# A projection stage in four slots a chunk, with the router's columns behind the values

## The diff under test

The weights' tile gets 8 more columns, and the router's weights lie behind the 512 columns of the values. The values and the logits of 128 rows are made together, as two halves of 260 columns each in a PSUM bank of its own. The group for the router alone, the transposes of its logits and ScalarE's eviction of them are gone; the bias is added by VectorE from the copied rows. A chunk is worked in four equal slots: a pair of queries or keys, then the two halves for 128 rows. ScalarE copies two halves of 260 columns a slot in place of one tile of 512, between its two roundings of the rotated parts, and stores 128 rows of values a slot in place of 512 a chunk. The transposes for the next chunk move from the first two pairs to the second and third slot. The statistics of a chunk are made in the last slot two chunks ahead, in place of the start of the chunk before.

```diff
-        w = [sb(f"w_part{n}", [P, KD, OC], f32r) for n in range(2)]
-        rw = [sb(f"rw_part{n}", [P, KD, E], f32r) for n in range(2)]
-        rb_sb = sb("rb_sb", [E, 1], f32)
+        w = [sb(f"w_part{n}", [P, KD, OC + E], f32r) for n in range(2)]
+        rw = [w[n][:, :, OC:OC + E] for n in range(2)]
+        rb_sb = sb("rb_sb", [P, E], f32)
...
-        v_sb = sb("v_sb", [P, TPC, D], f32)
-        lt = sb("logitsT", [E, 2, CH], f32)
+        v_sb = sb("v_sb", [P, TPC, D + E], f32)
         tp = [ps(f"transposed{n}") for n in range(2)]
         qkp = [ps(f"qk_half{n}") for n in range(4)]
-        vp = [ps(f"v_psum{n}") for n in range(2)]
+        vp = [ps(f"v_half{n}") for n in range(2)]
...
+        HALF = (D + E) // 2
...
             normalise(0, 0, 0, first=True)
             for k in range(KD):
                 low_part(0, 0, k)
+            statistics(1, 0, 1)
             with dve.Fori(0, B) as b:
                 for c, j, b1, j1 in chunks(b):
-                    statistics(c + 1, b1, j1)
                     normalise(c + 1, b1, j1)
-                    dve.wait_ge(qk_full, c * 2 * NPAIR + UP)
                     cs, sn = cos_sb[:, j * CH:(j + 1) * CH], sin_sb[:, j * CH:(j + 1) * CH]
                     for r in range(NPAIR):
                         q, m = c * NPAIR + r, r % 2
                         dve.wait_ge(rots, (q - 1 if r else q) * 2 + UP)
                         for h, factors in ((0, (cs, sn)), (1, (sn, cs))):
                             dve.wait_ge(qk_full, q * 2 + h + 1 + UP)
                             for half in range(2):
                                 nc.vector.tensor_tensor(prod[:, m, h, half, :], qkp[2 * m + h][:, :],
                                                         factors[half], ALU.mult).then_inc(prods, 1)
-                            if 2 * r + h < KD:
-                                low_part(c + 1, j1, 2 * r + h)
+                            if 0 <= 2 * (r - 1) + h < KD:
+                                low_part(c + 1, j1, 2 * (r - 1) + h)
                         if r:
                             rotated_low(c, r - 1)
-                        if r == 1:
-                            dve.wait_ge(rt_full, 2 * c + 2 + UP)
-                            nc.vector.tensor_copy(logits[:, bass.ds(c * TPC, TPC), :],
-                                                  vp[0][:, 0:TPC * E].rearrange("p (t e) -> p t e", e=E)).then_inc(lg_cp, 1)
+                        if r == NPAIR - 1:
+                            statistics(c + 2, b + (j + 2) // CPB, (j + 2) % CPB)
                     rotated_low(c, NPAIR - 1)
+                    dve.wait_ge(v_cp, (c + 1) * 2 * TPC + UP)
+                    bias = rb_sb[:, :].rearrange("p (o e) -> p o e", o=1).to_broadcast([P, TPC, E])
+                    nc.vector.tensor_tensor(logits[:, bass.ds(c * TPC, TPC), :], v_sb[:, :, D:D + E], bias,
+                                            ALU.add).then_inc(lg_cp, 1)
         @block.gpsimd
         def _(pool):
...
             with act.Fori(0, B) as b:
                 for c, j, b1, j1 in chunks(b):
-                    act.wait_ge(v_out, c * 16 + UP)
-                    for t in range(TPC):
-                        act.wait_ge(v_full, c * TPC + t + 1 + UP)
-                        nc.scalar.activation(v_sb[:, t, :], vp[t % 2][:, :], ACT.Copy).then_inc(v_cp, 1)
-                        if t == 1:
-                            deviation(c + 1, j1)
-                    act.wait_ge(v_cp, (c + 1) * TPC + UP)
-                    act.dma_start(rows(v_d, c), v_sb[:, :, :]).then_inc(v_out, 16)
-                    act.wait_ge(rt_full, 2 * c + 1 + UP)
-                    nc.scalar.activation(lt[:, j % 2, :], vp[0][0:E, :], ACT.Identity, bias=rb_sb[:, 0:1])\
-                        .then_inc(lt_cp, 1)
-                    store_rows(c + 1, j1)
-                    act.wait_ge(qk_full, c * 2 * NPAIR + UP)
-                    for k in range(KD - 1):
-                        high_part(c + 1, j1, k)
+                    deviation(c + 1, j1)
+                    act.wait_ge(lg_cp, c + UP)
                     for r in range(NPAIR):
                         q, m = c * NPAIR + r, r % 2
-                        act.wait_ge(qk_out[m], (c * 2 + r // 2) * 64 + UP)
                         for h in range(2):
+                            if 0 <= 2 * (r - 1) + h < KD:
+                                high_part(c + 1, j1, 2 * (r - 1) + h)
+                        for h in range(2):
+                            if h == 0:
+                                act.wait_ge(v_out[r], c * 16 + UP)
+                            act.wait_ge(v_full, (c * TPC + r) * 2 + h + 1 + UP)
+                            nc.scalar.activation(v_sb[:, r, h * HALF:(h + 1) * HALF], vp[h][:, 0:HALF],
+                                                 ACT.Copy).then_inc(v_cp, 1)
+                            if h == 0:
+                                act.wait_ge(qk_out[m], (c * 2 + r // 2) * 64 + UP)
                             rotated(c, r, h)
+                        act.wait_ge(v_cp, (c * TPC + r + 1) * 2 + UP)
+                        act.dma_start(v_d[bass.ds(c * CH + r * P, P), :], v_sb[:, r, 0:D]).then_inc(v_out[r], 16)
                         if r == 0:
-                            high_part(c + 1, j1, KD - 1)
-            act.wait_ge(v_out, NCH * 16 + UP)
+                            store_rows(c + 1, j1)
+            for t in range(TPC):
+                act.wait_ge(v_out[t], NCH * 16 + UP)
             for m in range(2):
                 act.wait_ge(xn_out[m], (NCH // 2 + (m == 0)) * 16 + UP)
...
                     n = j % 2
                     pe.wait_ge(t_lo, (c + 1) * KD + UP)
-                    pe.wait_ge(lg_cp, c + UP)
-                    for t in range(TPC):
-                        pe.wait_ge(v_cp, c * TPC + max(0, t - 1) + UP)
-                        for m, (k, (a, w2)) in enumerate([(k, p) for k in range(KD) for p in PASSES]):
-                            last = nc.tensor.matmul(vp[t % 2][:, :], xT[n][a][:, k, t * P:(t + 1) * P],
-                                                    w[w2][:, k, 2 * D:3 * D], start=m == 0, stop=m == 3 * KD - 1)
-                        last.then_inc(v_full, 1)
-                    pe.wait_ge(v_cp, c * TPC + TPC - 1 + UP)
-                    for m, (k, (a, w2)) in enumerate([(k, p) for k in range(KD) for p in PASSES]):
-                        last = nc.tensor.matmul(vp[0][0:E, :], rw[w2][:, k, :], xT[n][a][:, k, :],
-                                                start=m == 0, stop=m == 3 * KD - 1)
-                    last.then_inc(rt_full, 1)
                     for r in range(NPAIR):
                         for h in range(2):
...
                                 last = nc.tensor.matmul(qkp[2 * (r % 2) + h][:, :], w[w2][:, k, col:col + P],
                                                         xT[n][a][:, k, :], start=m == 0, stop=m == 3 * KD - 1)
                             last.then_inc(qk_full, 1)
-                            if (r, h) == (0, 1):
-                                pe.wait_ge(lt_cp, c + 1 + UP)
-                                pe.sem_inc(passed, 1)
-                                for u in range(TPC):
-                                    last = nc.tensor.transpose(vp[0][:, u * E:(u + 1) * E],
-                                                               lt[:, n, u * P:(u + 1) * P], ident_sb[0:E, 0:E])
-                                last.then_inc(rt_full, 1)
-                            if 2 * r + h < KD:
-                                turn(c + 1, j1, 2 * r + h)
+                            if 0 <= 2 * (r - 1) + h < KD:
+                                turn(c + 1, j1, 2 * (r - 1) + h)
+                        for half in range(2):
+                            pe.wait_ge(v_cp, c * 2 * TPC + max(0, 2 * r + half - 1) + UP)
+                            col = 2 * D + half * HALF
+                            for m, (k, (a, w2)) in enumerate([(k, p) for k in range(KD) for p in PASSES]):
+                                last = nc.tensor.matmul(vp[half][:, 0:HALF], xT[n][a][:, k, r * P:(r + 1) * P],
+                                                        w[w2][:, k, col:col + HALF], start=m == 0,
+                                                        stop=m == 3 * KD - 1)
+                            last.then_inc(v_full, 1)
-        "rb": arr(L0_ffn_router_b).reshape(E, 1),
+        "rb": np.tile(arr(L0_ffn_router_b).reshape(1, E), (P, 1)),
```

More of the change, by code:

```diff
@@ L189, in _ @@
                     act.wait_ge(w_in[k], 16)
-                    nc.scalar.activation(w[0][:, k, :], wraw[:, k, :], ACT.Copy).then_inc(high, 1)
+                    nc.scalar.activation(w[0][:, k, 0:OC], wraw[:, k, :], ACT.Copy).then_inc(high, 1)
             @block.vector
@@ L195, in _ @@
                     dve.wait_ge(high, k + 1)
-                    nc.vector.tensor_tensor(w[1][:, k, :], wraw[:, k, :], w[0][:, k, :].bitcast(f32),
```

(9 more changed lines are left out.)

## What the kernel has to compute

```python
xn = _layernorm(x, axis=-1)
s = _L0_attn_ref(xn, L0_attn_W_qkv, L0_attn_W_out)
g = _silu(_L0_ffn_ref(xn, L0_ffn_router_w, L0_ffn_router_b, ...))
x = x + s * g

# in _L0_attn_ref
qkv = jnp.einsum('bti,oi->bto', x, W_qkv)
q, k, v = ...
q = _apply_rope(q, cos_sin)
k = _apply_rope(k, cos_sin)

# in _L0_ffn_ref
router_logits = x_flat @ router_w + router_b
topk_weights, topk_indices = jax.lax.top_k(router_logits, k=TOP_K)
```

## Baseline

| | |
|---|---|
| time before, median of 3 runs | 4445.66 us (4444.78 to 4447.04) |
| the profiled execution | 4442.8 us, span 4441.1 us |
| granted TensorE clock, mean of the span | 0.981 |
| TensorE busy over the span | 4273.4 us (96%) |
| 316.67 to 357.08 us (one chunk): busy TensorE, VectorE, ScalarE, GpSimd | 38.80, 21.12, 9.81, 15.29 us of 40.41 |
| the same stretch: granted clock, DMA rate | 1.00, 181 GB/s |

### Its profile

One profiled execution on the slowest core, in us unless ns is written; L12 is line 12 of the kernel. 1 busy time (PEld: TensorE's weight loads), 2 busy tenths in 40 slices (PEclk: granted clock), 3 DMA queues, 4 the chain that ended last, 5 costly groups with the idle time before them and its releaser, 6 DMA issues. The chain is left out here.

```text
span 4441.1 us, 94604 instructions
## 1 busy us (share of the span) xinstructions
PE 4273.4 (96%) x26716; PEld 2827.3 (64%) x26716; DVE 2945.6 (66%) x5386; ACT 2340.1 (53%) x4728; POOL 2392.1 (54%) x2516
## 2 busy tenths in 40 slices
PE   7999994999999999999999999989999999999898
PEld 5777773555555555545545455459999999999633
DVE  4555557777677777767777777637666676767465
ACT  2222220555555555555555555567777777777311
POOL 2334332788878888878888788751111111111454
PEclk9999995999999999999999999989999999999999
DMA  4555555243323434314434224248888888888797
GB/s 173 197 172 181 183 192 131 73 104 94 94 65 83 101 94 103 87 55 102 99 94 102 68 72 103 68 135 246 245 246 246 246 246 246 246 246 246 225 346 274
DMA packets 419083, 702.41 MB, mean 158 GB/s; under 512 B 40720, under 2 KB 146320, under 8 KB 412432
## 3 DMA queue, kind: packets, MB, share of 16 engines
q1 hardware_dynamic: 346768, 522.41, 42.3%
q0 software_dynamic: 26880, 88.10, 6.2%
q10 hardware_dynamic: 45184, 88.61, 5.4%
HBM read 487.71 MB, written 210.24 MB: 157 GB/s over the span
## 5 line engine op out<-in xcount | busy, mean ns | idle before, releaser
L1051 DVE TENSOR_REDUCE attend_piece_max<-attend_s_psum 128x1 f32<-128x512 f32 (+3 forms) x2560 | 1432.4, 603 | 533.5 <-PE attend_s_psum L1137 519.4
L1109 ACT ACTIVATE attend_probsT<-attend_t_psum 128x512 f32<-128x512 f32 (+3 forms) x2560 | 1237.1, 536 | 968.2 <-PE attend_t_psum L1160 924.3
L1000 POOL TENSOR_TENSOR attend_prob_sums<-attend_probsT 128x512 f32<-128x512 f32 (+1 forms) x1024 | 1211.3, 1212 | 393.8 <-ACT attend_probsT L1109 393.0
L1137 PE MATMUL attend_s_psum<-attend_operands_k_rows,attend_operands_q_rows 96*128 96x512 f32 (+3 forms) x2560 | 1038.1, 409 | 1.2 <-DVE attend_piece_max L1051 1.2
L1160 PE MATMUL attend_t_psum<-attend_operands_q_rows,attend_operands_k_rows 98*128 98x512 f32 (+3 forms) x2560 | 1014.0, 407 | 4.6 <-ACT attend_probsT L1109 2.7
L1343 POOL TENSOR_TENSOR experts_hidden_part<-experts_hidden,experts_hidden_part 128x256 fp32r<-128x256 f32 x284 | 218.8, 770 | 998.6 <-ACT experts_hidden_part L1400 998.6
L1311 DVE TENSOR_TENSOR experts_weights_part<-experts_raw,experts_weights_part 128x512 fp32r<-128x512 f32 x852 | 582.6, 722 | 121.0 <-ACT experts_weights_part L1306 114.3
L1160 PEld LDWEIGHTS attend_t_psum<-attend_operands_q_rows,attend_operands_k_rows 98*128 98x128 f32 x2560 | 498.6, 196 | 180.5 <-ACT attend_probsT L1109 104.2
L1170 PE MATMUL attend_o_psum<-attend_probsT,attend_operands_v_blocks 128*32 128x512 f32 (+3 forms) x5120 | 603.4, 543 | 3.6 <-ACT attend_o_sum L1115 3.4
L1137 PEld LDWEIGHTS attend_s_psum<-attend_operands_k_rows,attend_operands_q_rows 96*128 96x128 f32 x2560 | 508.4, 199 | 126.8 <-DVE attend_piece_max L1051 69.9
L1306 ACT ACTIVATE experts_weights_part<-experts_raw 128x512 fp32r<-128x512 f32 x852 | 492.3, 618 | 0.0
(11 more groups left out here) (133 smaller groups left out, 4164.3 us busy)
## 6 DMA issues: line engine op xcount, KB each, us to landing
experts_raw<-in_wg SPq DMA_DIRECT2D x71, 1024.0 KB, 5.2
experts_raw<-in_wu SPq DMA_DIRECT2D x71, 1024.0 KB, 5.2
experts_raw<-in_wd SPq DMA_DIRECT2D x71, 1024.0 KB, 7.8
attend_operands_k_rows<-kT_parts SPq DMA_DIRECT2D x48, 1024.0 KB, 14.2
attend_operands_q_rows<-qT_parts SPq DMA_DIRECT2D x192, 256.0 KB, 5.1
experts_x_rows<-sorted_rows SPq DMA_DIRECT2D x284, 128.0 KB, 7.3
expert_rows<-experts_y_rows ACTq DMA_DIRECT2D x71, 512.0 KB, 6.3
qT_parts<-project_rotated_part SPq DMA_DIRECT2D x128, 256.0 KB
```

What stands on the lines that cost most here:

```text
L1000: nc.gpsimd.tensor_tensor(dst, first, pt[:, b % PR, 0:w], ALU.add).then_inc(added, 1)
L1051: nc.vector.tensor_reduce(mx[:, s, h, t, piece:piece + 1], s_ps[i % SU][:, 0:w], AX, ALU.max).then_inc(s_used, 1)
L1109: nc.scalar.activation(pt[:, i % PR, 0:w], t_ps[i % TR][:, 0:w], ACT.Exp, scale=SCALE)\
L1137: last = nc.tensor.matmul(dst[:, 0:w], qt[c][0:KQ, h, t * P:(t + 1) * P], kt[par][0:KQ, h, piece * CH:piece * CH + w], start=piece < c, st ...
```

## A guess before measuring

TensorE was taken to bound the projection: 24.2 + 11.7 = 35.9 us a chunk, 4.3 us less, 68 us over 16 chunks, plus 1 or 2 us from the drain, giving 4376 us (range 4362 to 4394 us).

## On the chip

The edit saved 1.7% of the run time.

| | before | after |
|---|---|---|
| time, median of 3 runs | 4445.66 us | 4373.18 us (4366.53 to 4374.59) |
| ratio, with 95% interval | | 0.9833 (0.9813 to 0.9852) |
| the profiled execution's span | 4441.1 us | 4371.5 us |
| TensorE busy over the span | 4273.4 us | 4217.6 us |
| granted clock, mean of the span | 0.981 | 0.981 |

The kernel became 72 us faster by the medians, 69.6 us by the two spans. The next stage starts 69.7 us earlier, and from there to the end both spans run 3746.2 us. So the whole difference is in the projection.

A forecast was written before the change was run, and what follows sets the result against it.

The forecast's parts named there:

- TensorE is the bound and has no slack: Projection: TensorE sets the pace at 40.20 us a chunk, its only gap the 1.37 us wait for ScalarE's copy.
- eight groups of 260 columns take 11.7 us: Projection's values: 1.46 us for each group of 12 matmuls, estimated from 1.44 us for 256 columns in the experts' stage.
- pairs and transposes take 24.2 us without the turning of the logits: Rest of a projection chunk on TensorE: 24.58 us before, with 0.41 us for turning the logits to go.
- 16 chunks of 4.3 us give 68 us: Whole projection: each chunk falls to 35.9 us, 4.3 us less, and nearly all of the 68 us reaches the end.
- the drain would be 1 to 2 us shorter: End of the projection: 1 or 2 us more gained, as the last pair's products end before the last values.
- ScalarE's copies, now in the middle of its order, would not hold a value half's PSUM bank: Projection slots: if the bank were held 1.4 us a slot, chunk 41.5 us, kernel about 4467 us; slower had chance 0.05.
- the statistics in the last slot delay that pair's low part, but cost nothing: Last slot of a projection chunk: the low part comes later, but has a whole slot before its buffer is wanted.

## Review

### Why the prediction was right, and which of its terms were off

The main cause of the 72 us: TensorE sets the pace of the projection, and within a chunk it got less to do and nothing to wait for. A chunk went from 40.20 to 35.51 us with no idle time of TensorE inside it. Of these 4.69 us, the router's own group is the largest part: put back alone, it made the chunk 2.80 us longer and the kernel 46.3 us slower (4419.51 against 4373.18 us).

- That TensorE is the bound and has no slack: held. The group put back cost its full 2.79 us in each chunk. With 8 output partitions it takes as long as a group of the same 512 columns with 128 output partitions (2.77 us from 333.12 to 335.89). The Trainium skill, "TensorE: Matmul & The Clock Gate", section "Step-by-step: what each phase is for", says that a matmul's throughput goes by the columns streamed through alone; the two groups agree with that. Eight columns behind 512 cost almost nothing: a slot's two halves took 2.92 us on average, and a value group before took 2.86 us (half of 364.21 to 369.92). Eight weights under 512 streamed columns cost a whole group.
- That eight groups of 260 columns take 11.7 us, worked out from the pace of 256 columns in another stage: held, 11.69 us (2.96, 2.97, 2.88 and 2.88 us in the four slots). The values with their wait had taken 12.84 us (15.62 us from 357.08 to 372.70, less 2.78 us for the router). This is 1.15 us a chunk: the 1.37 us that TensorE no longer waits for ScalarE's copy, less 0.22 us.
- That pairs and transposes take 24.2 us without the turning of the logits: off by 0.4 us. They took 23.82 us (35.51 less 11.69), so 0.76 us went and not the 0.41 us of the turning's own row; where the other 0.35 us lay, no run shows. With 2.78 and 1.15 us that gives the 4.69 us.
- That 16 chunks of 4.3 us give 68 us: the sum came out, in part by luck, and two of its terms did not. An undisturbed chunk gained 4.69 us, which would be 75 us; TensorE's part of the stage shrank by 67.4 us only (645.1 to 577.7 us). The step missed that the loop's returns, which showed no gap before, now cost time: three gaps (2.05, 1.79 and 1.65 us from the end of the halves' pace to the next start) and slower pairs behind them (1.9 us together, nearly all of it one pair at a granted clock of 0.76), 7.4 us in all. That is about as much as 16 chunks gained beyond the forecast (0.39 us each, 6.2 us), and so the two misses hid each other. With a hint on the return of this one loop the gaps were gone, TensorE's last pair came 7.6 us earlier and the kernel took 4366.26 us.
- That the drain would be 1 to 2 us shorter, as the last pair ends before the last values: held, a little undersized, 2.5 us. From TensorE's last matmul to the next stage it took 14.6 us, and 17.1 us before; from the end of the last pair it took 17.6 us, and 17.2 us before.
- That ScalarE's copies, now in the middle of its order, would not hold a value half's PSUM bank: held, with room. In one slot the second half was copied from 361.91 us, and TensorE wanted its bank at about 367.2 us (365.75 plus one half of 1.44 us). The slots are what makes this room. With the same 260-column halves run at the head of the chunk and the pairs back to back, the kernel took 4477.63 us: ScalarE stood before a store, TensorE waited 4.8 us a chunk for a bank, and then ran the next halves at a lower clock. So the router's columns behind the values are no gain by themselves; with that order they leave the kernel slower than it was.
- That the statistics in the last slot delay that pair's low part, but cost nothing: the second held, and the delay did not show. The low part waited 0.55 us for ScalarE's rounding, which a store had held for 2.04 us, and not for the statistics. Their place also brought nothing that the runs tell from the noise: put back to the head of the chunk, with the slots kept, the chunk was again 35.51 us and the kernel took 4377.92 us (4369.63 to 4381.17). What it gives is room: the normalised rows are ready 5.1 us before the transposes, in place of 0.5 us.

ScalarE's timeline with VectorE's in the kernel after, across the start of a chunk at 360.18 us, shows the room of the last two points:

```profile
361.37 0.63 ACT L390 ACTIVATE project_rotated_part<-project_rotated 128x512 fp32r<-128x512 f32 x1 [2.04 <-DMA qT_parts<-project_rotated_part]
361.91 0.37 ACT L411 ACTIVATE project_v_sb<-project_v_half 128x260 f32<-128x260 f32 x1
...
362.86 1.12 DVE L319 TENSOR_TENSOR project_rotated_part<-project_rotated,project_rotated_part 128x512 fp32r<-128x512 f32 x1 [0.55 <-ACT project_rotated_part L390]
...
364.39 1.92 DVE L305 TENSOR_SCALAR project_xn<-project_xin,project_mv,project_rstd 128x512 f32<-128x512 f32 x4 [0.23 <-DVE project_rstd L298]
...
367.39 0.39 ACT L411 ACTIVATE project_v_sb<-project_v_half 128x260 f32<-128x260 f32 x1 [4.19 <-PE project_v_half L463]
```

ScalarE rounds the rotated part, copies the second half and is done with it 4.9 us before TensorE needs the bank (361.91 + 0.37 against 367.2). VectorE's low part at 362.86 us, the one behind the statistics, started when the second rounding was done (0.55 us of waiting), and the normalised rows at 364.39 us end at 366.31 us, with the transposes at 371.40 us. The next copy, at 367.39 us, waited 4.19 us for TensorE.

### What to carry to other kernels

On the engine that sets the pace, count streamed columns: a small product of the same rows as a large one belongs behind the large one's columns, not in a group of its own. But look at the PSUM banks first: smaller groups fill two banks sooner, and the engine that empties them must come round as often; spread the groups over the work of the others, or the wait grows (here from 1.4 to 4.8 us a chunk) and the clock falls with it. A sum of terms can come out right while a larger gain and a new cost cancel, so read an undisturbed chunk and the whole stage both.

### What was not expected of the hardware

The return of a loop cost TensorE 1.5 to 1.9 us of idle time in the kernel after, at all three returns, while before the values' matmuls followed the pairs at the same returns with no gap (at 156.61, 316.67 and 477.54 us). The hint on the return took the gaps away. The lines of the queue for instructions show what went with them (packets, MB, share of the engines' span; the kernel before, the kernel after, the kernel after with the hint):

```profile
q8 instruction: 150, 2.46, 0.2%
q8 instruction: 178, 2.92, 0.3%
q8 instruction: 151, 2.47, 0.2%
```

In the kernel after, each of the loop's four iterations has 8 or 9 of these packets. In the kernel before the first two iterations have 4 and 2 and the others none; with the hint the first has 6 and the others none. The hint changes TensorE's loop alone, so the packets that it removed are instructions of that loop, fetched once more in each iteration. The Trainium skill, "Runtime: NRT & Kernel Launch", section "Instruction fetch mechanics", says that a taken branch to a target outside the window that is held forces a fetch before execution can go on; the gaps and packets, both gone with the hint, agree with that.

The fetch does not always show as a gap. With the value halves at the head of the chunk, and no hint, the iterations had 8 or 9 packets too, and TensorE went on at the returns with no idle time (at 199.56, 369.57 and 539.95 us). There two pairs of 512 columns stand ahead of the return, where the kernel after has two halves of 260 columns. That the longer work ahead covers the fetch is likely, and not shown, as what stands behind the return differs as well. Why the loop of before was not fetched again is open too.

The clock fell behind some short gaps and not behind others. In the kernel after it was 0.76 for the pair behind the 1.89 us gap, and 1.00 behind those of 1.62 and 1.49 us, where the pairs took 5.67 and 5.66 us. The kernel before had such a fall as well: behind the one wait of 2.12 us, at 81.83 us, two value groups took 7.26 us at 0.76, and behind the other 14 waits, of 1.02 to 1.61 us, about 5.7 us at 1.00. With the router's group put back it was 0.76 behind a return's gap of 1.77 us, and with the statistics put back behind one of 1.95 us. Behind the gaps of 4.5 to 5.9 us, with the values at the head, it was 0.73 to 0.85.
